# First attention: q, k, v and gate projections as two fp16 matmuls over stacked halves, attend ten units behind the scores

**Profile.** The page is one execution under the profiler, slowest core; times in us unless marked ns, Lnnn a source line. Parts: engine busy times, 40 slices in busy tenths (PEclk is TensorE's granted clock), DMA queues, the critical chain, the costliest instruction groups (busy, mean ns, idle before and its releaser), DMA issues. The chain is left out here.

```text
span 3100.3 us, 49133 instructions
## 1 busy us (share of the span) xinstructions
PE 2795.9 (90%) x18838; PEld 1120.9 (36%) x18838; DVE 2134.2 (69%) x3010; ACT 1939.4 (63%) x2843; POOL 1099.3 (35%) x1030
## 2 busy tenths in 40 slices
PE   6885999999999999999999669999997999999475
PEld 4442233333333333333333234444443554454221
DVE  3443988888988888888888855455444455555567
ACT  2233888888888888888889635555553434333153
POOL 5541332232233232233222234444443222222376
PEclk9995999999999999999999879999997999999688
DMA  7650111110111111111111011211210000000011
GB/s 192 178 149 21 42 39 27 37 41 22 39 41 30 30 41 29 32 41 34 27 41 35 7 56 56 78 60 62 76 56 0 1 0 0 0 0 0 7 54 48
DMA packets 81718, 133.74 MB, mean 43 GB/s; under 512 B 27202, under 2 KB 29379, under 8 KB 81667
## 3 DMA queue, kind: packets, MB, share of 16 engines
q1 hardware_dynamic: 69890, 91.09, 10.8%
q0 software_dynamic: 11776, 41.97, 4.7%
HBM read 77.93 MB, written 4.72 MB: 27 GB/s over the span
## 5 line engine op out<-in xcount | busy, mean ns | idle before, releaser
L717 DVE TENSOR_REDUCE nmax<-ring 128x1 f32<-128x1024 f32 x1024 | 1189.3, 1211 | 122.6 <-PE ring L654 121.5
L767 ACT ACTIVATE exps<-ring,nmax 128x1024 f32<-128x1024 f32 x1024 | 1140.3, 1114 | 201.8 <-DVE nmax L717 200.4
L668 PE MATMUL outT<-exps,vz 128*32 128x256 f32 x8192 | 640.6, 391 | 1.6 <-POOL vz L798 1.1
L654 PE MATMUL ring<-k_stack,q_stack 96*128 96x512 f16 x2048 | 619.0, 387 | 21.1 <-DMA k_stack<-split_lo 13.7
L798 POOL TENSOR_TENSOR vz<-v,rz 128x128 f32<-128x128 f32 x257 | 102.5, 399 | 1038.5 <-DVE rz L724 953.6
L1038 ACT ACTIVATE hid<-hps,b 128x1024 f32<-128x1024 f32 x256 | 283.2, 1113 | 219.9 <-PE hps L981 219.8
L668 PEld LDWEIGHTS outT<-exps,vz 128*32 128x32 f32 x8192 | 168.9, 108 | 419.2 <-issue 337.6
L1424 DVE TENSOR_SCALAR a<-sps 128x1024 f32<-128x1024 f32 x128 | 156.1, 1220 | 212.0 <-PE sps L1325 210.4
L1458 ACT ACTIVATE a<-a 128x1024 f32<-128x1024 f32 x128 | 135.3, 1057 | 253.5 <-DVE a L1424 253.5
L654 PEld LDWEIGHTS ring<-k_stack,q_stack 96*128 96x128 f16 x2048 | 120.7, 98 | 457.6 <-ACT exps L767 313.5
L991 PE MATMUL yps<-hid,w 128*64 128x512 f32 x1024 | 268.7, 603 | 13.2 <-ACT hid L1038 13.2
(11 more groups left out here) (233 smaller groups left out, 3555.2 us busy)
## 6 DMA issues: line engine op xcount, KB each, us to landing
wb<-m_spread SPq DMA_DIRECT2D x256, 128.0 KB, 3.0
q_stack<-split_hi SPq DMA_DIRECT2D x256, 64.0 KB, 2.0
k_stack<-split_hi SPq DMA_DIRECT2D x256, 64.0 KB, 2.0
q_stack<-split_lo SPq DMA_DIRECT2D x128, 64.0 KB, 2.0
k_stack<-split_lo SPq DMA_DIRECT2D x128, 64.0 KB, 2.0
out_h<-h SPq DMA_DIRECT2D x16, 256.0 KB
win<-in_table,idx POOLq DMA_INDIRECT x128, 3.9
w1f<-in_m_w SPq DMA_DIRECT2D x2, 512.0 KB
```

The lines of the kernel that those rows point to most:

```text
L654: last = nc.tensor.matmul(tile[:, j * HALF:(j + 1) * HALF], q_st[e.group][:, e.head, e.tile * P:(e.tile + 1) * P], k_st[e.group][:, e.head ...
L668: last = nc.tensor.matmul(outT[h * DH:(h + 1) * DH, quarter], vz[:, e.n % EG, h * DH:(h + 1) * DH], e_sb[:, e.n % EG, h, quarter], start=f ...
L717: nc.vector.tensor_reduce(nmax[:, e.head:e.head + 1], ring[e.slot][:, :], axis=AX.X, op=ALU.max, negate=True).then_inc(max_done.sem, 1)
L767: nc.scalar.activation(e_sb[:, k, e.head, :], tile[:, :], ACT.Exp, bias=nmax[:, e.head:e.head + 1], scale=1.0, accum_out=zsum[:, k, e.head ...
```

**Old kernel.**

| | before |
|---|---|
| median of three runs, us | 3097.99 |
| the profiled execution's own time, us | 3103.21 |
| its span, us | 3100.3 |
| mean granted TensorE clock | 0.955 |
| TensorE busy, us (share) | 2795.9 (90%) |
| VectorE busy | 2134.2 (69%) |
| ScalarE busy | 1939.4 (63%) |
| GpSimd busy | 1099.3 (35%) |

**Reference program.**

```python
def _L0_attn_ref(x, ln_gamma, ln_beta, W_qkv, W_gate, b_gate, W_final, b_final):   # x: 16 x 1024 x 64, H, D = 8, 32
    normed = (x - mu) / jnp.sqrt(var + EPS) * ln_gamma + ln_beta
    q, k, v = jnp.split(normed @ W_qkv.T, 3, axis=-1)          # then to 8 heads of 32
    gate = jax.nn.sigmoid(to_heads(x @ W_gate.T + b_gate))
    scores = jnp.einsum('bhid,bhjd->bhij', q, k) * D ** (-0.5)
    attn = jax.nn.softmax(scores, axis=-1)
    out = jnp.einsum('bhij,bhid->bhjd', attn, v) * gate
    return x + out.reshape(B, N, H * D) @ W_final.T + b_final
```

**Modification.**

- xT (normed input in the lower 64 rows, plain input in the upper 64) is split on GpSimd into fp16 halves (events high_x, low_x), and four DMAs stack them: `n_stack` and `y_stack` hold both halves of one input over 128 rows.
- The weights are loaded into both halves of the rows, multiplied by 64 and split once into fp16 high and low on VectorE. A projection of q, k, gate or v becomes two fp16 matmuls over 128 rows (high weights, low weights) in place of one fp32 matmul over 64 rows. The factor 64 is taken out in the scales that follow.
- LAG goes from 8 to 10, and the tables are moved accordingly.
- The stacking DMAs of the high halves are issued when the high half is done, and not together with the low ones.
- TensorE waits for the stacking of the next batch's input before its first q, and no longer for VectorE's reading of the ring.

```diff
--- before.py
+++ after.py
@@ -95,8 +95,10 @@
 
 def attention0_weights(ctx, nc, wqkv, wgate, bgate, wfin, bfin, gamma, beta):
     w = Weights(ctx, nc, "a0")
-    w.w_n = w.tensor("w_qkv", [P, 3 * HEADS * DH], (lambda t: t[LOWER, :], wqkv))
-    w.w_y = w.tensor("w_gate", [P, HEADS * DH], (lambda t: t[UPPER, :], wgate))
+    w.w_n = w.tensor("w_qkv", [P, 3 * HEADS * DH], (lambda t: t[UPPER, :], wqkv),
+                     (lambda t: t[LOWER, :], wqkv))
+    w.w_y = w.tensor("w_gate", [P, HEADS * DH], (lambda t: t[UPPER, :], wgate),
+                     (lambda t: t[LOWER, :], wgate))
     w.w_f = w.tensor("w_fin", [P, GROUPS, D], (whole, wfin.rearrange("(g p) o -> p g o", p=P)))
     w.b_g = w.tensor("b_gate", [P, GROUPS], (whole, bgate))
     w.b_f = w.tensor("b_fin", [P, D], (whole, bfin.partition_broadcast(P)))
@@ -471,19 +473,21 @@
 RING = 3
 EG = 4
 UNITS = GROUPS * TILES * HG
-LAG = 8
+LAG = 10
+WSA = 64.0
 
 
 
 READER = {"score": "act", "q": "act", "k": "act", "gate": "act", "xT": "dve", "v": "dve", "proj": "dve"}
 
-OWN = {8: ("q", 1), 12: ("k", 1), 15: ("high_q", 1), 17: ("low_q", 1), 18: ("high_k", 1), 20: ("low_k", 1),
-       27: ("v", 1), 29: ("gate", 1)}
-
-PREV = {14: ("proj", 0), 34: ("proj", 1)}
-
-NEXT = {22: ("stage", 0), 25: ("base", 0), 32: ("xT", 0), 40: ("q", 0), 43: ("high_q", 0), 44: ("low_q", 0),
-        48: ("k", 0), 50: ("high_k", 0), 51: ("low_k", 0), 56: ("v", 0), 58: ("gate", 0)}
+OWN = {10: ("q", 1), 13: ("k", 1), 14: ("high_q", 1), 15: ("low_q", 1), 18: ("high_k", 1), 19: ("low_k", 1),
+       24: ("v", 1), 28: ("gate", 1)}
+
+PREV = {16: ("proj", 0), 37: ("proj", 1)}
+
+NEXT = {22: ("stage", 0), 26: ("base", 0), 33: ("xT", 0), 34: ("high_x", 0), 35: ("low_x", 0), 42: ("q", 0),
+        45: ("k", 0), 46: ("high_q", 0), 47: ("low_q", 0), 50: ("high_k", 0), 51: ("low_k", 0), 52: ("v", 0),
+        57: ("gate", 0)}
 
 
 class Event:
@@ -498,7 +502,7 @@
 
 
 def prep_events():
-    return [Event("stage"), Event("base"), Event("xT"), Event("q"), Event("high_q"), Event("low_q"),
+    return [Event("stage"), Event("base"), Event("xT"), Event("high_x"), Event("low_x"), Event("q"), Event("high_q"), Event("low_q"),
             Event("k"), Event("high_k"), Event("low_k"), Event("v"), Event("gate")]
 
 
@@ -558,6 +562,10 @@
         sb = lambda name, shape, dt=F32: ctx.enter_context(nc.sbuf_tensor(name, shape, dt))
         w_n, w_y, w_f, b_g, b_f, aff = w.w_n, w.w_y, w.w_f, w.b_g, w.b_f, w.aff
         xT = sb("xT", [P, T])
+        wn_hl = [sb(f"wn_{n}", [P, 3 * HEADS * DH], F16) for n in ("hi", "lo")]
+        wy_hl = [sb(f"wy_{n}", [P, HEADS * DH], F16) for n in ("hi", "lo")]
+        n_st = sb("n_stack", [P, T], F16)
+        y_st = sb("y_stack", [P, T], F16)
         split_in = [sb(f"split_in{i}", [P, T]) for i in range(2)]
         yn = split_in[0][:, :].rearrange("p (t c) -> p t c", t=TILES)
         hi = [sb(f"split_hi{i}", [P, T], F16) for i in range(2)]
@@ -592,6 +600,9 @@
         e_free = s("e_free", EG)
         out_free = s("out_free", 1)
         staged = s("staged")
+        xT_ready = s("xT_ready")
+        x_stacked = s("x_stacked")
+        w_chain = s("w_chain")
         copied = s("copied")
         split_done = s("split_done")
         stacked = [s(f"stacked{g}") for g in range(GROUPS)]
@@ -611,17 +622,23 @@
         def _(sp):
             def body(b, b_next, events):
                 for e in events:
-                    if e.kind not in ("low_q", "low_k"):
+                    if e.kind[:4] not in ("high", "low_"):
                         continue
-                    i = 0 if e.kind == "low_q" else 1
+                    sp.wait_ge(split_done.sem, split_done.take())
+                    if e.kind in ("high_x", "low_x"):
+                        part, halves = (hi[0], (LOWER, UPPER)) if e.kind == "high_x" else (lo[0], (UPPER, LOWER))
+                        sp.dma_start(n_st[halves[0], :], part[LOWER, :]).then_inc(x_stacked.sem, 16)
+                        sp.dma_start(y_st[halves[1], :], part[UPPER, :]).then_inc(x_stacked.sem, 16)
+                        continue
+                    i = 0 if e.kind[-1] == "q" else 1
                     stack = (q_st, k_st)[i][e.n]
-                    parts = ((hi[0], lo[0], hi[0]), (hi[1], hi[1], lo[1]))[i]
-                    sp.wait_ge(split_done.sem, split_done.take())
-                    for n, part in enumerate(parts):
+                    part = (hi if e.kind[:4] == "high" else lo)[i]
+                    for n in {"high_q": (0, 2), "low_q": (1,), "high_k": (0, 1), "low_k": (2,)}[e.kind]:
                         for h in range(HG):
                             sp.dma_start(stack[n * DH:(n + 1) * DH, h, :],
                                          part[h * DH:(h + 1) * DH, :]).then_inc(stacked[e.n].sem, 16)
-                split_done.settle(sp)
+                for q in (split_done,):
+                    q.settle(sp)
             turns(sp, body)
 
         @block.tensor
@@ -629,10 +646,9 @@
             slot_free["act"].open(pe)
             out_free.open(pe)
             w.wait(pe)
-            pe.wait_ge(w_scaled.sem, w_scaled.take())
+            pe.wait_ge(w_scaled.sem, w_scaled.take(2))
 
             def body(b, b_next, events):
-                unread = 0
                 for e in events:
                     if e.kind in READER:
                         tile = ring[e.slot]
@@ -643,12 +659,10 @@
                             pe.wait_ge(staged.sem, staged.take())
                         if e.kind == "proj" and e.final:
                             pe.wait_ge(out_free.sem, out_free.take())
+                        if e.kind == "q" and e.n == 0:
+                            pe.wait_ge(x_stacked.sem, x_stacked.take(4 * 16))
                         free = slot_free[e.slot_reader]
-                        unread += (READER[e.kind] == "dve") - (e.slot_reader == "dve")
                         pe.wait_ge(free.sem, free.take())
-                        if e.kind == "q" and e.n == 0 and unread:
-                            xT_read = slot_free["dve"]
-                            pe.wait_ge(xT_read.sem, xT_read.taken + unread)
                     if e.kind == "score":
                         for j in range(2):
                             last = nc.tensor.matmul(tile[:, j * HALF:(j + 1) * HALF],
@@ -677,16 +691,19 @@
                         last.then_inc(item_done["dve"].sem, 1)
                     elif e.kind in ("q", "k", "gate"):
                         col = e.n * P + (HEADS * DH if e.kind == "k" else 0)
-                        weight, rows = (w_y, UPPER) if e.kind == "gate" else (w_n, LOWER)
+                        weight, stack = (wy_hl, y_st) if e.kind == "gate" else (wn_hl, n_st)
                         for j in range(2):
-                            last = nc.tensor.matmul(tile[:, j * HALF:(j + 1) * HALF], weight[rows, col:col + P],
-                                                    xT[rows, j * HALF:(j + 1) * HALF], start=True, stop=True)
+                            cols = slice(j * HALF, (j + 1) * HALF)
+                            for n in range(2):
+                                last = nc.tensor.matmul(tile[:, cols], weight[n][:, col:col + P], stack[:, cols],
+                                                        start=(n == 0), stop=(n == 1))
                         last.then_inc(item_done["act"].sem, 1)
                     elif e.kind == "v":
                         col = 2 * HEADS * DH + e.n * P
                         for t in range(TILES):
-                            last = nc.tensor.matmul(tile[:, t * P:(t + 1) * P], xT[D:P, t * P:(t + 1) * P],
-                                                    w_n[D:P, col:col + P], start=True, stop=True)
+                            for n in range(2):
+                                last = nc.tensor.matmul(tile[:, t * P:(t + 1) * P], n_st[:, t * P:(t + 1) * P],
+                                                        wn_hl[n][:, col:col + P], start=(n == 0), stop=(n == 1))
                         last.then_inc(item_done["dve"].sem, 1)
                     elif e.kind == "proj":
                         for i in range(TILES // 2):
@@ -697,7 +714,7 @@
                         last.then_inc(item_done["dve"].sem, 1)
                     elif e.kind == "out" and e.final:
                         pe.drain().then_inc(sums_ended.sem, 1)
-                for q in (w_scaled, *slot_free.values(), out_free, vz_done, staged, *stacked):
+                for q in (w_scaled, *slot_free.values(), out_free, vz_done, staged, x_stacked, *stacked):
                     q.settle(pe)
             turns(pe, body)
 
@@ -708,7 +725,15 @@
             nc.vector.memset(aff[0:D, 0:1], 1.0)
             nc.vector.memset(aff[0:D, 1:2], 0.0)
             nc.vector.tensor_scalar(b_g[:, :], b_g[:, :], 0.5, None, ALU.mult).then_inc(b_scaled.sem, 1)
-            nc.vector.tensor_scalar(w_f[:, :, :], w_f[:, :, :], 0.5, None, ALU.mult).then_inc(w_scaled.sem, 1)
```

(26 more changed lines are left out.)

**Forecast.** TensorE was taken to pace the first attention, VectorE close behind: 5.8 us saved a batch, 87 us over 15 batches, less some 8 us at the start, about 79 us less: 3019 us, stated as 3020, range 2990 to 3062 us.

**Outcome.** Run time went down by 1.8%.

The changed kernel takes 3042.94 us (median of four runs, 3041.66 to 3050.21) against 3097.68 us before on the same chip: a ratio of 0.9824, 95% interval 0.9813 to 0.9836, or 54.7 us less. Its profiled execution took 3048.0 us from the first to the last instruction, before 3100.3.

The account below looks back on a forecast made before the run.

Parts of the forecast that it names:

- What bounds the first attention: First attention: TensorE paces it, but not by far, busy 394.59 of 400 us against VectorE's 352.88 and ScalarE's 348.92.
- What TensorE saves: TensorE's projections: an item falls from 1.91 us to 1.0 to 1.1; eight items a batch save some 7 us.
- What is left of it in a batch: First attention: VectorE's 81 us of work plus bubbles of a few tenths of a us give 86 us a batch, 5.8 saved.
- The longer lag: First attention: it gives GpSimd's values more time and should take some short waits away; no size given.
- The start: Once, at the start: weight splitting, two more GpSimd passes and the stacking DMAs cost some 8 us.
- the way to a slower kernel that the prediction named: GpSimd's passes and stacking DMAs late before the next batch's q: ring stands, about 3115 us; chance of slower 0.07.

**Why the prediction was right in direction and range, and where it was off.**

The main cause of the measured 54.7 us is the shorter projections on TensorE: with these alone, in the old order, the kernel took 3040.4 us, and with the new order alone 3119.7 us, against 3097.9 us before.

**What bounds the first attention: right.** The prediction held that TensorE paces it, with VectorE and ScalarE close behind. When the row maximum was taken over half a row in the kernel before, TensorE was busy for 400 of 400 us and a batch came out at 90.0 us of 91.85. So TensorE's work was 98% of a batch, and VectorE and the ring of tiles held up no more than 1.9 us.

**What TensorE saves: right in kind, a little low.** The prediction put a q, k, gate or v item at 1.0 to 1.1 us and the saving at some 7 us a batch. The work of an item is 0.87 us (q, k, gate) or 0.9 (v), and the saving in work is 8.4 us. Up to the next score, waits for a ring tile included, the medians are 0.96 us for q and k, 1.16 for gate and 1.20 for v. The estimate came from half of a unit's 1.11 us, which held two score matmuls; four matmuls in a row are 0.215 us apart. The Trainium skill, "TensorE: Matmul & The Clock Gate", section "Back-to-back issue gap", gives a formula for an isolated matmul, about 216 ns for 512 columns at the full clock, and measured figures for a stream of weight loads and matmuls, about 131 ns for 512 columns. These four matmuls, each with its weight load, agree with the formula and not with the 131 ns; the measurement decides. An fp32 item took 1.91 us for two matmuls, 0.95 each, 4.4 times an fp16 one. The Trainium skill, "FP8 and Floating Point Precision", section "TensorE Precision Notes", has true fp32 in four passes through the array; the trace agrees roughly.

**What is left of it in a batch: the step that failed.** The prediction said that VectorE stands close with 81 us of work and that each item in the ring leaves it "a bubble of a few tenths of a us", so a batch of 86 us, 5.8 saved. The 81 us were right. The bubbles were too small: the trace of the kernel before already had eleven waits of 10.8 us in a batch, up to 1.79 us each, and in one batch of the changed kernel eight waits of VectorE sum to 6.9 us, six of them between 0.8 and 1.3 us. A batch is 88.14 us, and 3.7 us are saved. The 2.1 us between, times 15, are 32 us. The 8 us that the start was to cost, and did not, brought the miss down to 24: 3042.9 us against a sum of 3019 and a stated 3020. That two misses partly cancelled was luck.

**Why the bubbles are so long.** An item stands between two scores on TensorE, and it takes one of three ring tiles. So TensorE can't run ahead to cover the time: the score behind the item waits for its tile until ScalarE has finished an older exp, and VectorE then waits for the score. Two runs show that this loop, and not TensorE's work, held a batch. With the maximum over half a row the changed kernel fell by 59 us to 2984.1 us, a batch to 84.4 us, and TensorE was back at 98%. With exp over half a row, which leaves VectorE's and TensorE's work as they are, it fell to 3007.0 us and a batch to 85.7 us. ScalarE's own work was not the limit, since with the shorter maximum it was as before. And less work on TensorE gave nothing: without the low weight halves, 3.5 us less a batch, the kernel took 3048.2 us, though half of that saving was lost to a lower granted clock; at the full clock it would have given an estimated 0.5 us a batch. So of the 8.4 us that TensorE lost in work, 3.7 arrived, and the 4.7 left by subtraction became waiting on TensorE. Its recorded idle time grew from 1.2 to 4.2 us a batch, mostly waits for ScalarE to free a ring tile (8.1 us before and 27.2 after, from 600 to 1,400 us); the recorded ends of matmuls are modelled and hide the rest. How much of what is left belongs to the ring's three tiles alone stays open, since no other number of tiles was tried.

**The longer lag: wrong.** The prediction expected it to take away short waits for GpSimd's values. It took the waits away (TensorE's weight loads waited 65 us for them from 400 us to the end of the first attention before, 13 after), but they were not what ended last. The new order alone made the kernel 22 us slower: VectorE's waits grew from 10.8 to 12.5 us a batch. The k projection, now right behind a unit with a double attend (2.9 us between two scores, VectorE idle for 1.9), has 0.45 us of that. The rest stands behind the gate and output projections, and what lengthened it stays open. With the short fp16 items the order matters less: 3040.4 us in the old one and 3042.9 in the new, with overlapping intervals, though a batch is 0.5 us longer in the new (88.14 against 87.66).

**The start: right in kind.** It was put at 8 us once. The preparation grew by 4.5 us, and the first batch made that good. GpSimd's two more passes a batch and the stacking DMAs were never late for a later batch: TensorE's matmuls waited for the stacked input in the preparation alone (8.6 us), so the way to a slower kernel that the prediction named did not come about.

**What to carry to other kernels.**

When the busiest engine of a pipeline stands at 98% and the next at 88%, work taken from the first gives time only until the second's work plus its bubbles is reached; count those bubbles in the trace (here 10.8 us a batch before) before pricing the gain, and expect most of them to stay. In a ring of three tiles with one strict order of items, an inserted item can leave a bubble on an engine that doesn't read it, and its place among the units can matter as well as its length (22 us with the fp32 items here). A wait that vanishes from the profile is no gain in itself: 52 us of waits of the weight loads for the values went and the time did not follow.

**What the runs showed of the hardware.**

- Without the low weight halves TensorE's granted clock fell to half once in each batch, in the middle of a stage that otherwise ran at the full clock. The engine had been busy for 2.45 of the 4 us before the fall, and the clock then stood at 1.2 GHz for some 3.4 us. The changed kernel, with more work in the same units, kept the full 2.4 GHz there. So less work on TensorE lowered its speed here. The Trainium skill, "TensorE: Matmul & The Clock Gate", section "What's actually happening", ties the clock to recent activity and names these two levels, and this trace agrees.
- In the preparation of the changed kernel VectorE and GpSimd slowed each other. GpSimd's two additions to h took 1.58 and 1.86 us beside VectorE's casts and subtraction, and 1.26 us each without them before. VectorE's cast of 256 columns took 1.35 us, as long as the one of 768: it began at 257.01 beside GpSimd's second addition, which ended at 258.21, and ended just after it. These are the lines of the timeline after:

```profile
253.80 1.35 DVE L733 CAST wn_hi<-w_qkv 128x768 f16<-128x768 f32 x1
254.70 1.58 POOL L856 TENSOR_TENSOR h<-h,b_fin 128x512 f32<-128x512 f32 x1
255.19 1.90 DVE L735 TENSOR_TENSOR wn_lo<-w_qkv,wn_hi 128x768 f16<-128x768 f32 x1
256.35 1.86 POOL L858 TENSOR_TENSOR h<-h,split_in 128x512 f32<-128x512 f32 x1
257.01 1.35 DVE L733 CAST wy_hi<-w_gate 128x256 f16<-128x256 f32 x1
```

The Trainium skill, "SBUF — State Buffer", section "Who interferes with whom", says that casts in a two-port mode and VectorE instructions with two SBUF inputs contend with GpSimd for a shared port pair, and that a reduction does not. The trace agrees with both: with the first by the times above, with the second as the row maxima took 1211 ns on average before and after, although GpSimd was busier by a quarter.
